# A two-layer post-norm decoder on one Trainium2 core: the first self-attention with two heads packed per matmul pair, its stacks re-laid and its loads re-ordered

## The chip, the cores and the metric

The kernel runs on one core of a Trainium2 chip, as one launch. The metric is the device time of one execution in microseconds. Five engines work side by side and meet through semaphores: TensorE (PE, with weight loads listed as PEld), VectorE (DVE), ScalarE (ACT), GpSimd (POOL) and SyncE (SP), which here only issues DMAs. An engine carries out its own instructions in the order in which they are written.

## The reference

Input is `x` (4 batches, 512 tokens, 128 channels), a context of 4 x 77 tokens, and the weights. Six sublayers follow each other, each as `x = layernorm(x + sublayer(x))`: self-attention, cross-attention, a spiking feed-forward, an RWKV-like recurrence, a rotated cross-attention and a mixture of experts. Only the first is touched by the change:

```python
def _L0_attn_ref(x, w_Q, w_K, w_V):            # 16 heads of 8 channels
    q, k, v = (x @ w).reshape(4, 512, 16, 8).transpose(0, 2, 1, 3)   # each with its own w
    scores = einsum('bhtd,bhsd->bhts', q, k) / sqrt(8)
    probs = softmax(scores, axis=-1)
    attn = einsum('bhts,bhsd->bhtd', probs, v)
    return attn.transpose(0, 2, 1, 3).reshape(4, 512, 128)
```

So each of the 64 (batch, head) pairs has a 512 x 512 score matrix with a contraction over 8 channels, and the softmax subtracts the maximum of each of its rows.

## The kernel before

**Stacks.** The scores are wanted at fp32 quality from bf16 matmuls. Queries and keys are projected in fp32 (`proj`), then cut into three bf16 parts (ACT copies the high part, DVE subtracts, ACT copies the middle part, DVE subtracts: semaphores `q_hi`, `q_res`, `q_mid`, `q_lo`, and the same for `k`). SP then builds a stack for a batch: six DMAs for the queries into `q_st` and six for the keys into `k_st` (a view of `arena`), 128 KB each, one for each product of parts that is kept (`SLOTS` is 6). A stack fills 6 x 8 = 48 partitions; each head has 512 columns. The rows from 48 up are zero in `q_st` and one in `k_st`. Both stacks have room for two batches (`b % 2`), so batch 2 waits until batch 0 has been used.

**Two score matmuls.** For each head the scores are made twice. In "a" (`kind == "a"`, four per head) they come out with queries on the partitions, contraction over 125 rows; a DVE reduction over 512 columns takes the negative maximum of each query (`max_t`). For eight heads of a batch (a unit, `HALF`) PE turns the 32 columns of maxima (`max`), ACT and DVE cut them into three bf16 parts, and SP writes these by three DMAs into rows 125 to 127 of `q_st` (semaphore `m_dma0` to `m_dma7`). In "b" (`b_first` and `b`, four chunks of keys per head) the scores come out again with keys on the partitions, contraction over all 128 rows; since those three rows meet ones in `k_st`, the maximum is subtracted by the matmul itself. One ACT instruction takes the exponential of two such banks.

**Values.** `pv_first` and `pv` multiply the exponentials with the values in fp32, four heads at once in four 32-column strips of the PE array; ACT copies the sum (`copy`), PE turns it and DVE divides (`norm`), and once a batch is done comes the layer norm (`ln_a` on DVE, POOL and ACT, `ln_b`).

**Order.** The generator `self_steps` writes one list of steps, and every engine walks through that list and takes its own part. Step k (0 to 127) holds up to two "a", the two "b" of one exponential, and every second step a `pv`. The "a" run 24 steps ahead. Banks 4, 5 and 7 of PSUM take "a", `max`, `norm` and projections in turn (`ROUND`), banks 0 to 3 take "b", bank 6 takes `pv`. At steps 100, 104, 108 and 116 (`EARLY`) the first projections of the cross-attention are pulled in, and SP builds their stacks with 24 and then 6 and 6 DMAs (`cross_stack`).

**Loads.** SP's queue starts with all loads, 17 DMAs, and goes on with the stacks of batches 0 and 1. At the start POOL sets `q_st` to zero and DVE sets `k_st` to one.

Of the kernel before, what the change touches and what calls it, by code (L numbers as in the profile page):

```python
# [42 lines left out]
ROUND = (4, 5, 7)  # L43
HALF = NH // 2
# [11 lines left out]
def transformer(nc, d):  # L56
    ctx = ExitStack()
    with ctx:
        def sb(name, shape, dt=F32):
# [35 lines left out]
        max_p = sb("max_p", [HALF, 2, 3, SEQ], BF16)  # L95
        max_r = sb("max_r", [HALF, SEQ])

# [12 lines left out]
            k_res q_lo k_lo a_s a_max m_t m_hi m_res m_mid m_lo st exp pv ot ott attn ln_mv ln_rs ln_x ln_g  # L110
# [45 lines left out]
        k_st = arena[:, 8192:].bitcast(BF16).rearrange("p (u h q) -> p u h q", u=2, h=NH)  # L156
# [76 lines left out]
        def self_steps():  # L233


            made = 0
            yield ("proj", 0)
            yield ("stack", 0)
            yield ("proj", 1)
            yield ("stack", 1)  # L240
            n_a, late = NB * NH * TB, None
            for k in range(NB * NH * 2):
                if k in (16, 40):
                    yield ("proj", 2 if k == 16 else 3)
                if k in (32, 64):
                    yield ("stack", 1 + k // 32)
                if k in EARLY:
                    yield ("cross", EARLY.index(k))
                ahead = []
                if late is not None:  # L250
                    ahead.append(("max", late))
                    late = None
                while made < min(n_a, 2 * k + 48):
                    ahead.append(("a", made))
                    made += 1
                    if made % (HALF * TB) == 0:
                        late = made // (HALF * TB) - 1
                        if k == 0:
                            ahead.append(("max", late))
                            late = None  # L260
                ahead.insert(1 if k > 0 else len(ahead), ("b_first", k))
                yield from ahead
# [137 lines left out]
        N_SMALL = 13  # L400
# [3 lines left out]
        def _(sp):  # L404
            sp.dma_start(x_f[:, 0, :], d["x_f"][:, 0, :]).then_inc(S["load_x"], 16)
            sp.dma_start(mats[:, 0:3, :], d["mats"][:, 0:3, :]).then_inc(S["load_x"], 16)
            sp.dma_start(x_f[:, 1:NB, :], d["x_f"][:, 1:NB, :]).then_inc(S["load_x1"], 16)
            sp.dma_start(cols[:, :], d["cols"]).then_inc(S["load_s"], 16)
            sp.dma_start(mats[:, len(MATS) - 1, :], d["mats"][:, len(MATS) - 1, :]).then_inc(S["load_s"], 16)
            sp.dma_start(ctx_f[:, :], d["ctx_f"]).then_inc(S["load_s"], 16)  # L410
            sp.dma_start(x_t[:, :, :], d["x_t"]).then_inc(S["load_s"], 16)
            sp.dma_start(mask[:, :, :], d["mask"]).then_inc(S["load_s"], 16)
            sp.dma_start(rope_q[:, :, :], d["rope_q"]).then_inc(S["load_s"], 16)
            sp.dma_start(rope_k[:, :, :], d["rope_k"]).then_inc(S["load_s"], 16)
            sp.dma_start(router[:, :], d["router"]).then_inc(S["load_s"], 16)
            sp.dma_start(b2[:, :], d["b2"]).then_inc(S["load_s"], 16)
            sp.dma_start(tri[:, :], d["tri"]).then_inc(S["load_s"], 16)
# [19 lines left out]
            for kind, i, banks in self_attention():  # L437
                if kind == "stack":
                    sp.wait_ge(S["q_lo"], i + 1)
                    sp.wait_ge(S["setup"], 1 + i % 2)  # L440
                    if i >= 2:
                        sp.wait_ge(S["st"], NH * 2 * (i - 1))
                    stacks(q_st, i, parts[:, 2 * (i % 2)], Q_PART)
                    sp.wait_ge(S["k_lo"], i + 1)
                    sp.wait_ge(S["setup_dve"], 1 + i % 2)
                    stacks(k_st, i, parts[:, 2 * (i % 2) + 1], K_PART)
# [8 lines left out]
                elif kind == "max":  # L455
                    b, h0 = unit(i)
                    sp.wait_ge(S["m_lo"], i + 1)
                    for j in range(3):
                        at = MAX_ROW + j
                        sp.dma_start(q_st[at:at + 1, b % 2, h0:h0 + HALF, :], max_p[:, i % 2, j, :])\  # L460
                          .then_inc(S[f"m_dma{i}"], 16)
# [1233 lines left out]
```

## Time and profile before

| | us |
|---|---|
| runs | 1022.97, 1028.90, 1029.11; median 1028.9 |
| span of the profiled execution | 1023.7 |
| its own time | lies among the runs: the span is 0.7 above the fastest run, 5.2 below the median |
| first self-attention, start to its last layer norm | about 0 to 352 |
| its "a" matmuls begin | 40.8 |
| its "b" matmuls and exponentials begin | 73.1 and 73.8 |
| waits of PE for stacks of batches 2 and 3 | 5.8 and 8.6 |
| wait of PE for the last unit's maxima | 6.0 |

The profile is of one execution. A busy share counts instructions on an engine; overlapping instructions are counted once. A timeline row gives the start, the time covered, the engine, the line of the kernel, the instruction with output and inputs, a count where several were merged, and in brackets how long the engine had been idle before it and what released it. `PEclk` is the clock that TensorE was granted: 1.00 is 2.4 GHz, 0.50 is 1.2 GHz. The names `ps`, `q_st` and `arena` stand for the PSUM banks, the query stacks and the key stacks: `ps<-q_st,arena` is a "b" matmul, `ps<-arena,q_st` an "a" (the moving operand comes first), `ps<-arena,v_aug` a `pv`.

### The profile page before, as it was taken

What the parts mean: (1) busy time and instruction counts of PE and PEld (TensorE: products, weight loads), DVE (VectorE), ACT (ScalarE), POOL (GpSimd) and SP (SyncE); (2) the same over time, 40 slices, a digit from 0 to 9 for tenths busy, and PEclk for the clock granted to TensorE, in tenths of its full rate; (3) what the DMA queues carried; (4) which work ended last, traced back from release to release, by engine and by line L of the source; (5) the groups of instructions that cost most, each with busy time, mean ns of one, the idle gap of its engine ahead of it and who ended that gap; (6) DMA issues with size and microseconds to landing.
All of it is one profiled execution on the core that took longest, in us unless ns stands there. A gap on an engine that the chain in (4) does not pass through costs nothing.

```text
span 1023.7 us, 10437 instructions
## 1 busy us (share of the span) xinstructions
PE 633.1 (62%) x3583; PEld 329.2 (32%) x3604; DVE 620.5 (61%) x1267; ACT 449.2 (44%) x810; POOL 190.6 (19%) x255
## 2 busy tenths in 40 slices
PE   2488886858875668786552332331565585439993
PEld 1012222212221256553441221220333342337652
DVE  4387774766750477622877889877544343973543
ACT  2016564646664546554231644552243353024553
POOL 3000000000000244403432324312100001450121
PEclk8559997989997769887775555555677798668997
DMA  8500041050023220000000300020211200000000
GB/s 294 92 15 1 2 51 13 2 63 0 2 36 46 31 31 1 2 1 1 0 1 8 11 0 0 1 31 1 32 18 20 32 3 0 1 1 1 1 21 21
DMA packets 24900, 22.73 MB, mean 22 GB/s; under 512 B 8704, under 2 KB 24072, under 8 KB 24592
## 3 DMA queue, kind: packets, MB, share of 16 engines
q1 hardware_dynamic: 24848, 22.06, 13.2%
q8 instruction: 29, 0.48, 0.2%
q14 instruction: 23, 0.19, 0.1%
HBM read 7.08 MB, written 1.05 MB: 8 GB/s over the span
## 4 chain that ended last, share of the span: by engine, by line
PE 37%; DVE 28%; ACT 11%; issue 8%; DMA 7%; SPq 5%; POOL 3%; ACTq 0%; DVEq 0%; POOLq 0%
PE ps L517 29%; DMA arena<-parts 5%; PE ps L524 5%; DVE max_t L1156 3%; SPq L427 3%; ACT x_t L852 3%; PE ps L637 2%; SPq L434 2%; DVE ln_st L1113 1%; DVE arena L1425 1%; DVE arena L1211 1%; DMA q_st<-max_p 1%; DVE arena L1271 1%; DVE arena L1442 1%; DVE arena L1204 1%
## 5 line engine op out<-in xcount | busy, mean ns | idle before, releaser
L1156 DVE TENSOR_REDUCE max_t<-ps 128x1 f32<-128x512 f32 x256 | 159.1, 681 | 66.4 <-PE ps L517 66.3
L517 PE MATMUL ps<-arena,q_st 125*128 125x512 bf16 (+2 forms) x768 | 143.1, 297 | 85.0 <-DMA arena<-parts 42.6
L909 ACT ACTIVATE arena<-ps 128x1024 f32<-128x1024 f32 x128 | 128.8, 1024 | 95.8 <-PE ps L517 92.8
L1537 POOL TENSOR_TENSOR ln_rs<-ln_mv,consts 128x4 f32<-128x4 f32 x32 | 7.6, 239 | 628.6 <-DVE ln_mv L1116 628.5
L517 PE MATMUL ps<-arena,v_aug 128*32 128x512 f32 (+1 forms) x768 | 107.7, 634 | 26.7 <-ACT o_f L915 16.5
L517 PE MATMUL ps<-q_st,arena 128*128 128x512 bf16 (+1 forms) x299 | 109.6, 404 | 8.1 <-DMA q_st<-max_p 6.0
L517 PEld LDWEIGHTS ps<-arena,q_st 125*128 125x128 bf16 (+1 forms) x768 | 53.0, 110 | 188.7 <-DVE max_t L1156 72.5
L517 PE MATMUL ps<-mats,arena 128*128 128x128 f32 x544 | 77.3, 296 | 14.2 <-POOL arena L1605 12.5
L517 PEld LDWEIGHTS ps<-mats,arena 128*128 128x128 f32 x544 | 69.9, 205 | 24.6 <-DVE arena L1230 12.6
L524 PE MATMUL ps<-mats,x_t 128*128 128x128 f32 x80 | 20.0, 397 | 82.3 <-ACT x_t L852 82.3
L852 ACT ACTIVATE x_t<-ln_in,ln_rs 128x128 f32<-128x128 f32 x96 | 39.5, 485 | 35.9 <-POOL ln_rs L1540 35.9
L967 ACT ACTIVATE arena<-ps 77x1024 f32<-77x1024 f32 x32 | 32.4, 1020 | 48.8 <-PE ps L517 48.8
L524 PE MATMUL ps<-mats,arena 128*128 128x128 f32 x64 | 17.7, 433 | 57.8 <-DVE arena L1359 31.1
L517 PE MATMUL ps<-x_f,mats 128*128 128x512 f32 x72 | 47.5, 799 | 5.5 <-DMA mats<-in_mats 5.0
L637 PE MATMUL ps<-mats,arena 128*77 128x128 f32 x256 | 42.3, 323 | 8.9 <-ACT arena L927 4.8
L517 PEld LDWEIGHTS ps<-q_st,arena 128*128 128x128 bf16 (+1 forms) x320 | 32.6, 108 | 36.4 <-ACT arena L909 9.7
L1554 POOL TENSOR_TENSOR arena<-arena 128x1232 f32<-128x1232 f32 x16 | 36.0, 2247 | 43.0 <-DVE arena L1211 43.0
L524 PEld LDWEIGHTS ps<-mats,x_t 128*128 128x128 f32 x80 | 12.8, 198 | 91.0 <-ACT x_t L852 90.9
L1271 DVE TENSOR_REDUCE arena<-ps 128x6 f32<-128x462 f32 (+1 forms) x48 | 24.7, 578 | 27.8 <-PE ps L517 27.6
L637 PEld LDWEIGHTS ps<-mats,arena 128*77 128x77 f32 x256 | 35.2, 177 | 14.9 <-ACT arena L933 7.7
L517 PEld LDWEIGHTS ps<-arena,v_aug 128*32 128x32 f32 (+1 forms) x768 | 16.2, 110 | 66.2 <-issue 25.1
L1029 ACT ACTIVATE arena<-arena,consts,tok 128x128 f32<-128x128 f32 x64 | 26.4, 491 | 18.7 <-DVE tok L1382 18.7
(210 smaller groups left out, 1141.3 us busy)
## 6 DMA issues: line engine op xcount, KB each, us to landing
q_st<-parts SPq DMA_DIRECT2D x72, 128.0 KB
arena<-parts SPq DMA_DIRECT2D x24, 128.0 KB
mats<-in_mats SPq DMA_DIRECT2D x1, 2688.0 KB, 14.4
x_t<-in_x_t SPq DMA_DIRECT2D x1, 1024.0 KB
out_x<-x_t SPq DMA_DIRECT2D x16, 64.0 KB, 1.6
rows<-in_rows SPq DMA_DIRECT2D x1, 960.0 KB
arena<-parts SPq DMA_DIRECT2D x48, 19.2 KB
x_f<-in_x_f SPq DMA_DIRECT2D x1, 768.0 KB, 5.3
```

Of the source, the lines that this page charges most:

```text
L427: sp.dma_start(t[at:at + HD, b % 2, :, :], src[:, part_of[s], :])\
L434: sp.dma_start(t[at:at + HD, b // 2, :, :], parts[:, n % 4, part_of[s], columns:columns + width])\
L517: return nc.tensor.matmul(out, lhs, rhs, start=start, stop=stop, **k)
L524: last = nc.tensor.transpose(out[:, t * P:(t + 1) * P], src[:, t, :], ident)
L637: last = nc.tensor.transpose(out[0:CTX, tt * P:(tt + 1) * P], zs[:, b % 2, tt, 4 * t + j, :], ident)
L852: nc.scalar.activation(out[:, t, :], ln_in[:, u, t, :], ACT.Identity, scale=ln_rs[:, u, t, 1:2], bias=ln_rs[:, u, t, 3:4])\
L909: nc.scalar.activation(e_buf[:, g % 2, hh, :, :], ps[:, 2 * (i % 2):2 * (i % 2) + 2, :], ACT.Exp, scale=SCALE).then_inc(S["exp"], 1)
L967: nc.scalar.activation(e_c[:, g % 2, j:j + 2, :], ps[0:CTX, bank:bank + 2, :], ACT.Exp, scale=SCALE).then_inc(S["c_exp"], 1)
L1029: nc.scalar.activation(shifted_q[:, u, t * P:(t + 1) * P], weighed[:, u, t * P:(t + 1) * P], ACT.Identity, scale=tok[:, u, 5, t:t + 1], bi ...
L1156: nc.vector.tensor_reduce(max_t[:, u % 2, r % TB, r // TB:r // TB + 1], ps[:, banks[0], :], AX_X, ALU.max, negate=True).then_inc(S["a_max" ...
L1271: nc.vector.tensor_reduce(cm_t[:, b % 2, t, lo:hi], ps[:, banks[j], 0:(hi - lo) * CTX].rearrange("p (h k) -> p h k", k=CTX), AX_X, ALU.max ...
L1554: nc.gpsimd.tensor_tensor(z, z, x_mx[:, n % 2, :].unsqueeze(2).to_broadcast([P, NH, CTX]), ALU.subtract).then_inc(S["x_sub"], 1)
```

## The change

**Pairs.** Two heads now share the partitions. A stack of one head still has 48 rows, followed directly by the three rows of its maximum (51 in all); of two neighbouring heads the first lies on partitions 0 to 50, the second on 64 to 114 (`pair_last` sorts the weights' columns on the host). An "a" or "b" is now a pair of matmuls of 48 or 51 rows, one at partition 0 and one at partition 64, into two banks. The number of matmuls and of columns stays the same, and so do the 256 reductions and the 128 exponentials. `q_st` and `k_st` hold all four batches, so no batch waits for another's room, and the zeros in `q_st` are not needed; POOL now sets the ones.

**DMAs.** A stack is 24 DMAs of 64 KB (it was 12 of 128 KB). For batch 0 the 12 for the keys are issued by ACT, between its work for batches 0 and 1. A unit's maxima go out in two DMAs of three rows (it was three of one row).

**Maxima.** POOL cuts them into three parts before PE turns them, in bf16 and 24 rows at once, and one ACT copy follows; it was four fp32 turns, two ACT copies and two DVE subtractions after. PE's turn stands two steps behind the last "a" of its unit.

**Order.** Projections go one at a time; those of batches 2 and 3 stand at steps 4, 6, 8 and 24, 26, 28 (`LATER`; it was 16 and 40), their stacks at steps 6 and 26 (it was 32 and 64). Twelve small loads and the large load of weights are issued behind the stacks of batch 1.

```diff
+LATER = (4, 6, 8, 24, 26, 28)
...
+        q_pr = q_st[:, :, :, :].rearrange("p u (b h) q -> p (u b) h q", b=2)
+        k_pr = arena[:, 8192:].bitcast(BF16).rearrange("p (b h q) -> p b h q", b=NB, h=HALF)
+        def paired(t, b, rows_, j, p, lo, hi):
+            return t[64 * j:64 * j + rows_, b, p, lo:hi]
...
+            n_a = NB * HALF * TB
+            for k in range(n_a):
+                if k in LATER:
+                    yield ("proj", 6 + LATER.index(k))
+                if k in (LATER[1], LATER[4]):
+                    yield ("stack", 2 + LATER.index(k) // 3)
...
+                if k == 0:
+                    for i in range(18):
+                        yield ("a", i)
+                    yield ("max", 0)
+                    made = 18
+                while due and due[0][0] <= k:
+                    yield ("max", due.pop(0)[1])
+                while made < min(n_a, k + 24):
+                    yield ("a", made)
+                    made += 1
+                    if made % (HALF * TB // 2) == 0:
+                        due.append((k + 2, made // (HALF * TB // 2) - 1))
...
+        def stacks(queue, t, b, src, part_of):
+            for s in range(SLOTS):
+                for j in range(2):
+                    at = 64 * j + s * HD
+                    queue.dma_start(t[at:at + HD, b, :, :], src[64 * j:64 * j + 64, part_of[s], :])\
+                        .then_inc(S[f"stack_dma{b}"], 16)
...
                 if kind == "stack":
                     sp.wait_ge(S["q_lo"], i + 1)
-                    sp.wait_ge(S["setup"], 1 + i % 2)
-                    if i >= 2:
-                        sp.wait_ge(S["st"], NH * 2 * (i - 1))
...
+                    stacks(sp, q_pr, i, parts[:, 2 * (i % 2)], Q_PART)
+                    if i > 0:
+                        sp.wait_ge(S["k_lo"], i + 1)
+                        sp.wait_ge(S["k_ones"], i + 1)
+                        stacks(sp, k_pr, i, parts[:, 2 * (i % 2) + 1], K_PART)
+                    if i == 1:
+                        small_loads()
...
+                    for j in range(2):
+                        at = 64 * j + STACK
+                        sp.dma_start(q_pr[at:at + 3, b, h0:h0 + TB, :], max_p[12 * j:12 * j + 12, i % 2, :])\
                           .then_inc(S[f"m_dma{i}"], 16)
...
+                    for j in range(2):
+                        out = take(banks[j], ("a_max", 2 * i + j + 1))
+                        mm(out, paired(q_pr, b, STACK, j, p, t * P, t * P + P), paired(k_pr, b, STACK, j, p, 0, SEQ))\
+                            .then_inc(S["a_s"], 1)
...
+                    if i % 16 == 0:
+                        pe.wait_ge(S[f"m_dma{i // 16}"], 32)
+                    for j in range(2):
+                        out = take(2 * (i % 2) + j, ("exp", i + 1))
+                        last = mm(out, paired(k_pr, b, STACK + 3, j, p, c * P, c * P + P),
+                                  paired(q_pr, b, STACK + 3, j, p, 0, SEQ))
+                    last.then_inc(S["st"], 1)
...
+                elif kind == "stack" and i == 0:
+                    act.wait_ge(S["k_lo"], 1)
+                    act.wait_ge(S["k_ones"], 1)
+                    stacks(act, k_pr, 0, parts[:, 1], K_PART)
...
+                elif kind == "max":
...
+                    pool.wait_ge(S["a_max"], HALF * TB * (i + 1))
+                    if i >= 2:
+                        pool.wait_ge(S["m_t"], i - 1)
+                    after(nc.gpsimd.tensor_copy(hi, of))
+                    after(nc.gpsimd.tensor_tensor(left, of, hi, ALU.subtract))
+                    after(nc.gpsimd.tensor_copy(mid, left))
+                    nc.gpsimd.tensor_tensor(lo, left, mid, ALU.subtract).then_inc(S["m_s"], 1)
```

Where the instructions now stand shows best in three places. The first is SP's queue from the last load of the old order to the fourth stack; `parts` are the sources of stacks, `max_p` the maxima, `mats<-in_mats 128x5376` the large load of weights. Before:

```order
L421 DMA mats<-in_mats 128x5376
L427 DMA q_st<-parts 8x16x512 x6
L427 DMA arena<-parts 8x16x512 x6
L427 DMA q_st<-parts 8x16x512 x6
L427 DMA arena<-parts 8x16x512 x6
L460 DMA q_st<-max_p 1x8x512 x9
L427 DMA q_st<-parts 8x16x512 x6
L427 DMA arena<-parts 8x16x512 x6
L460 DMA q_st<-max_p 1x8x512 x6
```

Three units of maxima (nine DMAs) stood ahead of the stack of batch 2. The same place in the changed kernel, from the stack of batch 1's keys on:

```order
L439 DMA mats<-in_mats 128x5376
L471 DMA q_st<-max_p 3x4x512 x2
L415 DMA q_st<-parts 8x8x512 x12
L415 DMA arena<-parts 8x8x512 x12
L471 DMA q_st<-max_p 3x4x512 x2
L415 DMA q_st<-parts 8x8x512 x12
L415 DMA arena<-parts 8x8x512 x12
L471 DMA q_st<-max_p 3x4x512 x10
```

Now the maxima of unit 0 stand behind the large load, those of unit 1 behind the 24 DMAs of batch 2, and those of unit 2 behind the 24 of batch 3.

The second place is PE's list in the middle of the attention, two steps with the `pv` behind them. Before:

```order
L517 MATMUL ps<-arena,q_st 128x512
L517 MATMUL ps<-q_st,arena 128x512
L517 MATMUL ps<-arena,q_st 128x512
L517 MATMUL ps<-q_st,arena 128x512
L517 MATMUL ps<-arena,q_st 128x512
L517 MATMUL ps<-q_st,arena 128x512
L517 MATMUL ps<-arena,q_st 128x512
L517 MATMUL ps<-q_st,arena 128x512
L517 MATMUL ps<-arena,v_aug 32x512 x4
```

And in the changed kernel:

```order
L528 MATMUL ps<-arena,q_st 128x512 x2
L528 MATMUL ps<-q_st,arena 128x512 x2
L528 MATMUL ps<-arena,q_st 128x512 x2
L528 MATMUL ps<-q_st,arena 128x512 x2
L528 MATMUL ps<-arena,v_aug 32x512 x4
```

The count is the same; "a" and "b" no longer alternate one by one but two by two, each two at partitions 0 and 64.

The third place is POOL's list around its first arithmetic instruction; `ISA` is an instruction that the program places ahead of the first subtraction or addition. Before:

```order
L1529 CAST ident_b<-mats 128x128
L1537 ISA
L1537 TENSOR_TENSOR ln_rs<-ln_mv,consts 128x4
```

And in the changed kernel:

```order
L1545 CAST ident_b<-mats 128x128
L1571 CAST max_s<-max_t 128x8x4
L1572 ISA
L1572 TENSOR_TENSOR max_r<-max_t,max_s 128x32
L1573 CAST max_s<-max_r 128x8x4
L1574 TENSOR_TENSOR max_s<-max_r,max_s 128x8x4
```

The four POOL operations of a unit now come between its last reduction and PE's turn, and `ISA` stands inside those of unit 0.

## Rows read from the trace of the kernel before

**Rows 1.** The page's first line: span of the profiled execution.
```profile
span 1023.7 us, 10437 instructions
```

**Rows 2.** Windows: stretch, length, busy us of each engine, clock, DMA share, GB/s.
```profile
41.00:73.00 32.00, 28.81 (x52) 5.51 (x52) 29.09 (x49) 1.19 (x2) 0.00 (x0) 0.50 0.25 44
247.73:260.51 12.78, 11.76 (x67) 3.65 (x66) 10.38 (x19) 8.35 (x9) 0.00 (x0) 1.00 0.01 1
0.00:358.00 358.00, 251.68 (x1229) 79.51 (x1250) 213.43 (x380) 171.66 (x213) 20.16 (x27) 0.86 0.25 46
```

**Rows 3.** Lines by form, 0 to 352 us: busy, mean | idle before.
```profile
L1156 DVE TENSOR_REDUCE max_t<-ps 128x1 f32<-128x512 f32 x256 | 159.1, 681 | 66.4 <-PE ps L517 66.3
L909 ACT ACTIVATE arena<-ps 128x1024 f32<-128x1024 f32 x128 | 128.8, 1024 | 95.8 <-PE ps L517 92.8 <-remote 2.6
L517 PE MATMUL ps<-arena,q_st 125*128 125x512 bf16 x256 | 109.6, 437 | 54.7 <-DMA arena<-parts 42.6 <-DVE max_t L1156 8.0 <-DVE rest L1144 1.9
L517 PE MATMUL ps<-q_st,arena 128*128 128x512 bf16 x235 | 88.6, 396 | 7.6 <-DMA q_st<-max_p 6.0 <-ACT arena L909 1.0 <-issue 0.4
L517 PE MATMUL ps<-arena,v_aug 128*32 128x512 f32 x512 | 72.1, 637 | 16.6 <-ACT o_f L915 16.5 <-ACT arena L909 0.2
```

**Rows 4.** Timelines of PE and ACT: start, length, instruction, [idle before].
```profile
255.06 1.07 PE L517 MATMUL ps<-arena,v_aug 128*32 128x512 f32 x8 [0.87 <-ACT o_f L915]
...
260.51 1.02 ACT L909 ACTIVATE arena<-ps 128x1024 f32<-128x1024 f32 x1 [1.01 <-PE ps L517]
...
276.05 1.94 ACT L909 ACTIVATE arena<-ps 128x1024 f32<-128x1024 f32 x2 [1.01 <-PE ps L517]
```

**Rows 5.** Timelines, DVE and POOL: one maximum's residues, one small POOL operation.
```profile
85.98 0.68 DVE L1164 TENSOR_TENSOR max_r<-ps,max_p 8x512 f32<-8x512 f32 x1 [1.30 <-ACT max_p L901]
...
87.34 0.68 DVE L1167 TENSOR_TENSOR max_p<-max_r,max_p 8x512 bf16<-8x512 f32 x1 [0.68 <-ACT max_p L903]
...
148.82 0.20 POOL L1539 TENSOR_TENSOR ln_rs<-ln_mv,ln_rs 128x4 f32<-128x4 f32 x1
```

**Rows 6.** Timelines, start: last key residue, first reductions, first transposed scores.
```profile
11.09 0.69 DVE L1147 TENSOR_TENSOR parts<-rest,parts 128x512 bf16<-128x512 f32 x1 [0.68 <-ACT parts L889]
...
41.47 19.23 DVE L1156 TENSOR_REDUCE max_t<-ps 128x1 f32<-128x512 f32 x32 [21.08 <-PE ps L517]
...
73.14 0.63 PE L517 MATMUL ps<-q_st,arena 128*128 128x512 bf16 x1 [0.22 <-issue]
```

**Rows 7.** SyncE's queue: issuing time of loads and stacks.
```profile
8.11 0.43 SPq L421 DMA_DIRECT2D mats<-in_mats  x1
...
132.72 3.95 SPq L427 DMA_DIRECT2D q_st<-parts  x6
...
300.10 3.87 SPq L434 DMA_DIRECT2D q_st<-parts  x6
304.00 2.05 SPq L460 DMA_DIRECT2D q_st<-max_p  x3
```

**Rows 8.** Windows: DMA share and rate in three stretches.
```profile
4.00:20.00 16.00, 7.64 (x24) 4.43 (x24) 9.69 (x10) 5.49 (x10) 6.11 (x5) 0.88 1.05 419
20.00:55.00 35.00, 14.18 (x25) 2.57 (x25) 13.92 (x24) 0.00 (x0) 0.00 (x0) 0.50 0.55 89
134.00:158.00 24.00, 16.42 (x86) 5.88 (x86) 17.45 (x35) 13.26 (x17) 1.62 (x4) 0.96 0.57 65
```

**Rows 9.** Timelines, PE and DVE: batch 2's query projection, its last residue.
```profile
146.34 1.12 PE L517 MATMUL ps<-x_f,mats 128*128 128x512 f32 x2
...
149.75 0.69 DVE L1147 TENSOR_TENSOR parts<-rest,parts 128x512 bf16<-128x512 f32 x1 [0.69 <-ACT parts L889]
```

**Rows 10.** PE's timeline: three waits for a DMA.
```profile
160.29 1.03 PE L517 MATMUL ps<-arena,q_st 125*128 125x512 bf16 x2 [5.80 <-DMA arena<-parts]
...
230.99 1.04 PE L517 MATMUL ps<-arena,q_st 125*128 125x512 bf16 x2 [8.62 <-DMA arena<-parts]
...
316.09 1.89 PE L517 MATMUL ps<-q_st,arena 128*128 128x512 bf16 x4 [6.00 <-DMA q_st<-max_p]
```

More of the change, by code:

```diff
@@ L233, in self_steps @@
         def self_steps():
-            made = 0
-            yield ("proj", 0)
+            made, due = 0, []
+            for w in range(3):
+                yield ("proj", w)
             yield ("stack", 0)
-            yield ("proj", 1)
+            for w in range(3, 6):
+                yield ("proj", w)
             yield ("stack", 1)
[L241 to L246, printed above, removed]
+            n_a = NB * HALF * TB
[4 more added lines that the diff above has]
+                    yield ("stack", 2 + LATER.index(k) // 3)
                 if k in EARLY:
                     yield ("cross", EARLY.index(k))
[L249 to L254, printed above, removed]
-                    made += 1
[L256 to L262, printed above, removed]
+                if k == 0:
[7 more added lines that the diff above has]
+                    yield ("a", made)
+                    made += 1
+                    if made % (HALF * TB // 2) == 0:
+                        due.append((k + 2, made // (HALF * TB // 2) - 1))
                 g, hh = k // 4, k % 4
@@ L411, in _ @@
[L411 to L417, printed above, removed]
@@ L456, in _ @@
                     b, h0 = unit(i)
[L457 to L460, printed above, removed]
+                    sp.wait_ge(S["m_c"], i + 1)
+                    for j in range(2):
+                        at = 64 * j + STACK
+                        sp.dma_start(q_pr[at:at + 3, b, h0:h0 + TB, :], max_p[12 * j:12 * j + 12, i % 2, :])\
                           .then_inc(S[f"m_dma{i}"], 16)
@@ L564, in _ @@
                 elif kind == "a":
-                    u, r = divmod(i, HALF * TB)
-                    b, h0 = unit(u)
-                    h, t = h0 + r // TB, r % TB
+                    u, r = divmod(i, HALF * TB // 2)
+                    b, p0 = unit(u)
+                    p, t = p0 + r // TB, r % TB
                     if r == 0:
-                        pe.wait_ge(S[f"stack_dma{b}"], 16 * 2 * SLOTS)
-                    out = take(banks[0], ("a_max", i + 1))
-                    mm(out, tall(q_st, b, MAX_ROW, h, t * P, t * P + P), tall(k_st, b, MAX_ROW, h, 0, SEQ))\
-                        .then_inc(S["a_s"], 1)
+                        pe.wait_ge(S[f"stack_dma{b}"], 16 * 4 * SLOTS)
@@ L690, in rotated @@
                         pe.wait_ge(S["c_mx"], 3 * TB * (i + 1))
-                        out = take(banks[0], ("m_res", 2 * NB + i + 1))
+                        out = take(banks[0], ("m_res", i + 1))
                         for t in range(TB):
```

218 lines of the change are left out of this document (107 added, 111 removed).

## The prediction

> **What bounds the kernel now.** I read the page for the span first [rows 1], then windows, to see how much of it the change can reach: only the first 352 us or so. In that stretch no engine is busy throughout [rows 2]; what limits it changes, so I split it with the timelines.
>
> - 0 to 73 us, start. The key residue of batch 0 is there at 11.8 (11.09 + 0.69), but the first reduction starts at 41.5, and the first "b" at 73.1, after 48 "a" [rows 6]. The windows say why [rows 8]: up to 20 us the loads fill the DMA engines; then stacks move at 89 GB/s with just over half of the engines busy.
> - Steps 0 to 100. One cycle of eight steps takes 12.78 us, of which PE is busy 11.76, DVE 10.38, ACT 8.35 [rows 2]. PE is nearly the bound; once per cycle it waits for ACT's copy of bank 6 [rows 4]. The next cycle, with a maximum in it, takes 276.05 - 260.51 = 15.5 [rows 4]: DVE stands idle 1.30 and 0.68 us around two subtractions of 0.68 [rows 5]. Sixteen steps thus cost 28.3 us.
> - PE waits 5.8 us for the stack of batch 2, 8.6 for that of batch 3, and 6.0 for the last unit's maxima [rows 10].
>
> **The change, part by part.** b(k) is the pair of step k.
>
> *Start.* Of the loads only some 1.3 MB (by their shapes) now come before batch 0's stacks; at 419 GB/s [rows 8] that is 3 us, done before the residues are. The 24 DMAs hold the same 1.57 MB as 12 did. At 89 GB/s they take 17.7 us from about 10.5, so "a" starts near 29. Had ACT's queue engines of its own, the keys would be bound by their issue alone: a stack's DMA costs SP 0.66 (3.95 for six) whatever its size (0.65 at 300.10 too) [rows 7], and if ACT pays the same, 12 cost 7.9, to 19.7, and "a" would start near 23. The windows cannot tell, for only SP issued. I take 29. The Trainium skill, "DMA: Bandwidth & Descriptors", section "Issuing engines are not separate DMA queues", says that all issuers run on the same 16 engines and a second one saves issue time alone: by it 29, not 23; no run so far shows it.
>
> Then 48 reductions at 19.23 / 32 = 0.60 [rows 6] end at 58. But b(0) also needs the maxima of unit 0, whose DMAs stand behind batch 1's stacks and all small loads. ACT is free at 19.7, batch 1's query parts follow 3 us later; SP issues 24 DMAs x 0.66 = 15.8 and 13 loads x 0.43 [rows 7], until 44. In the queue: batch 1's data to 28.2 + 17.7 = 46, then 5.8 MB of loads (by their shapes) at 419 GB/s, 13.8, to 60; the maxima land near 62. The four POOL operations (0.20 each [rows 5], with gaps about 1.2) and `ISA`, which no row prices, lie in the 9 us between the last reduction of the unit (29 + 19 = 48) and 58; below that they cost nothing, above it they come on top. So b(0) at 62 in place of 73.1: **-11**. Ends: 58, if only the reductions count (-15), and 75, if the stacks move at the 65 GB/s of batch 2 [rows 8] (1.57 MB then take 24.2, twice, so 10.5 + 48.4 + 13.8 + 2; +2).
>
> *Pace of steps 0 to 100.* "a" runs at DVE's pace, a bank at a time, so I count its PE time in full. In "b" both matmuls are released together. If the two halves of the array work side by side, a pair costs 0.22 (half of 0.44; four "b" in a row at low clock took 1.89, so 0.47 each [rows 10], and half of that at the full clock), and PE's part of a cycle falls from 11.8 by 8 x 0.22 to 10.0. No row shows two row groups side by side; the nearest is `pv`, where eight records of 0.64 cover 1.07 [rows 3, 4]: column strips do overlap. The Trainium skill, "TensorE: Matmul & The Clock Gate", Part 3, measured four 32-row tiles at 3.07 times the speed of one after the other; by it the pair overlaps too. DVE is then the bound: 10.38 a cycle. The wait for the copy stays (DVE cannot run further ahead than three banks), some 1.4 with the hand-overs behind `pv`: 11.8. A cycle with a maximum loses its two DVE subtractions and their waits; I leave 1.0 for PE's turn and the bank that it holds: 12.8. Sixteen steps: 24.6 for 28.3, and 100 / 16 x 3.7 = **-23**. Ends: DVE's floor, 2 x 10.4 (-47); no overlap, 12.8 + 13.8 (-11). The projections stay; they only move.
>
> *Waits.* Steps 40 and 72 no longer wait for stacks: -14.4. But the maxima of units 1 and 2 now stand behind 24 DMAs each. Batch 2's query projection at step 4 (62 + 6) needs 4.1 us to its last residue (146.34 to 150.44 [rows 9]), so its stack starts at 72; at 65 GB/s it drains until 96.3 (issuing, 15.8, ends sooner). Before, the maxima issued at 304.0 behind six stack DMAs (0.79 MB, to 312 at 65 GB/s) were there at 316.1 [rows 7, 10]; with 3 us for that, unit 1's land at 99. b(16), which needs them, would be due at 62 + 16 x 1.54 + 4 for the three projections (1.12 each [rows 9], and hand-overs) = 90.6: wait 8. Likewise batch 3: step 24 at 111, stack from 115 to 139.6, maxima at 142.6, b(32) due at 127.6: wait 15. Sum 23 - 14.4 = **+9**. Ends: at 89 GB/s the waits are 2 and 7 (-5); +14 with another 5.
>
> *Steps 100 to the end.* The 24 + 6 DMAs of the cross-attention still stand ahead of the last unit's maxima, and b(112) came 16.0 us after the six began to issue (300.10 to 316.09 [rows 7, 10]); the 24 before them take another 24 x 0.66. So b(112) stays some 33 us behind step 100, whatever the pace. The last 16 steps have no "a" and get nearer to ACT's 1.02 [rows 3]: **-4** (0 to -6).
>
> *At no cost:* POOL's memsets and DVE's missing ones lie in the start's DMA time. The loads of the small tensors are wanted at step 38 at the earliest. Behind 352 us nothing changes.
>
> **Sum.** 1023.7 - 11 - 23 + 9 - 4 = 994.7: **995 us**. The profiled execution is 5.2 below the median of the runs; I add nothing for that.
>
> **The rivals.**
>
> 1. *PE falls behind in the slow clock (slower).* From 41 to 73 us PE was granted 0.50, though busy 28.8 of 32, fed one "a" at a time by DVE [rows 2]; the changed kernel is fed by DVE throughout, with half the rows per matmul. At 1.2 GHz sixteen steps cost 32 x 0.43 + 16 x 0.43 + 8 x 2.0 + 1.8 = 38 in place of 28.3: 100 / 16 x 10 = +62, less 11, plus 9, less 4: 1080. It decides from 33 of the 100 steps on (13.6 lost per 16 against a gain of 28). Against it: `pv` is fp32 work that at 1.2 GHz makes PE the bound, hence busy throughout, and after each wait of rows 10 the full clock came back. 7%.
> 2. *The pairs do not overlap.* For it: no row shows it. Pace -11 in place of -23: 1007. 13%.
> 3. *The new waits do not come.* The stacks run at 89 GB/s in mid-kernel as at the start, and DVE is kept at its floor: -11 - 45 - 5 - 4 = 959. For it: the rate did differ; against: 65 held for 24 us [rows 8]. 18%.
> 4. *The start gives nothing.* 65 GB/s from the start, or `ISA` above 9 us: +2 in place of -11, and the waits 5 longer: 1013. 13%.
>
> My forecast has 49%. Its own range is 978 to 1006.
>
> **Numbers.** The range runs from 959 (rival 3) over rivals 2 and 4 to 1016, and leaves out rival 1 and the edges. About 1% is what a measurement here can tell: 1018.6 and 1039.2. Faster: 49 + 18 + 12 + a little over half of rival 4 = 79%; within 1%: the rest of 4 and mixtures, 12%; slower: rival 1 and what I have not seen, 9%.
>
> **What would show it.** "a" starting near 29 and "b" near 62, with PE released by the maxima and not by DVE; in mid-kernel, pairs of "b" starting within some tens of ns of each other and a cycle near 11.8; PE waiting for `q_st<-max_p` before b(16) and b(32), some 8 and 15 us, and none for a stack at steps 40 and 72; a clock near 1.00 between the waits. I am wrong if the waits are absent, if "b" matmuls of a pair start 0.2 apart, or if the time from step 100 to b(112) shrinks.

## The result and the profile after

The changed kernel takes 1012.2 us (median of four runs, 1009.9 to 1014.6), the kernel before 1029.0 in the same job: a ratio of 0.985, 95% interval 0.981 to 0.990. The profiled execution is 15.7 us shorter than that of before, where 29 were forecast. The page's first line [rows 1]:

```profile
span 1008.0 us, 10509 instructions
```

The start of the exponential of a step (`arena<-ps`, L927 of the changed kernel) is a clock for the loop. Read from ACT's timeline of both kernels, in us; the last column is the change's gain (-) or loss (+) in that stretch:

| Stretch | Before | After | Difference |
|---|---|---|---|
| to step 0 | 73.81 | 72.23 | -1.6 |
| steps 0 to 8 | 10.29 | 22.75 | +12.5 |
| steps 8 to 24 | 35.06 | 27.17 | -7.9 |
| steps 24 to 32 | 15.54 | 25.48 | +9.9 |
| steps 32 to 40 | 17.38 | 14.23 | -3.2 |
| steps 40 to 80 | 95.65 | 72.05 | -23.6 |
| steps 80 to 100 | 35.50 | 32.05 | -3.5 |
| steps 100 to 127 | 57.46 | 56.31 | -1.2 |

So the change gains 41 us and gives 22 back in the two stretches that hold batch 2's and batch 3's projections. A further 2.7 us are lost behind the self-attention, in code that did not change.

Windows of the changed kernel: the start in five pieces [rows 8], then steps 0 to 8, 24 to 32 and 80 to 96 (columns as in [rows 2]):

```profile
4.00:20.00 16.00, 8.08 (x24) 4.87 (x24) 2.68 (x4) 2.80 (x5) 6.14 (x6) 0.90 0.43 101
20.00:40.00 20.00, 6.86 (x13) 1.14 (x13) 9.25 (x15) 2.79 (x5) 0.00 (x0) 0.50 0.58 76
40.00:56.00 16.00, 15.73 (x32) 3.02 (x31) 15.84 (x28) 0.57 (x1) 0.93 (x4) 0.50 1.08 122
56.00:68.00 12.00, 5.34 (x9) 0.85 (x9) 6.47 (x11) 0.00 (x0) 0.00 (x0) 0.50 0.91 350
...
72.23:94.98 22.75, 18.49 (x61) 4.62 (x57) 11.73 (x19) 10.88 (x13) 0.00 (x0) 0.58 0.32 47
122.15:147.63 25.48, 19.10 (x83) 5.35 (x85) 13.57 (x23) 10.83 (x15) 0.93 (x4) 0.71 0.46 63
233.91:258.65 24.74, 21.30 (x141) 5.01 (x141) 20.79 (x37) 17.58 (x20) 0.94 (x4) 1.00 0.01 2
```

From 40 to 56 us the DMA engines are full and move only 122 GB/s: the small loads run beside batch 1's stacks. In steps 0 to 8 neither DVE (11.7 of 22.8) nor ACT (10.9) is the bound, and PE is not full.

PE's timeline of the changed kernel, its first "a", the waits for maxima [rows 10], and two pairs of "b" and "a" from mid-kernel (number of instructions at the end):

```profile
32.78 1.03 PE L528 MATMUL ps<-arena,q_st 48*128 48x512 bf16 x3 [19.91 <-DMA arena<-parts]
...
71.58 0.61 PE L528 MATMUL ps<-q_st,arena 51*128 51x512 bf16 x2 [10.25 <-DMA q_st<-max_p]
...
146.91 0.61 PE L528 MATMUL ps<-q_st,arena 51*128 51x512 bf16 x2 [3.26 <-DMA q_st<-max_p]
...
241.96 0.39 PE L528 MATMUL ps<-arena,q_st 48*128 48x512 bf16 x2
242.19 0.38 PE L528 MATMUL ps<-q_st,arena 51*128 51x512 bf16 x2
...
297.62 1.04 PE L528 MATMUL ps<-q_st,arena 51*128 51x512 bf16 x4 [4.06 <-DMA q_st<-max_p]
```

Two matmuls of a pair take 0.38 us together, about what one took before (0.396 on average [rows 3]): they overlap. No wait for a stack is left at steps 40 and 72, but b(0) waits 10.25 us. The lines by form of the changed kernel [rows 3] say the same of the whole: 256 records of 0.428 cover 67.8 us.

```profile
L1171 DVE TENSOR_REDUCE max_t<-ps 128x1 f32<-128x512 f32 x256 | 158.9, 683 | 58.8 <-PE ps L528 58.8
L927 ACT ACTIVATE arena<-ps 128x1024 f32<-128x1024 f32 x128 | 130.0, 1025 | 81.4 <-PE ps L528 79.2
L528 PE MATMUL ps<-q_st,arena 51*128 51x512 bf16 x256 | 67.8, 428 | 18.2 <-DMA q_st<-max_p 17.6 <-ACT arena L927 0.5
```

Where b(0)'s wait comes from stands in SyncE's queue: unit 0's maxima are issued behind batch 1's stacks and 13 loads, one of which took 5.72 us to issue [rows 7: 0.43]. The maxima were ready at 55.23 (ACT's copy, 54.66 + 0.57) and issued at 56.66, so the slow issuing cost 1.4 us; the rest of the wait, to 71.58, is the transfer itself, queued behind the data of the loads, as the first run below bears out.

```profile
31.06 8.25 SPq L415 DMA_DIRECT2D arena<-parts  x12
39.35 0.64 SPq L427 DMA_DIRECT2D x_t<-in_x_t  x1
...
48.79 5.72 SPq L436 DMA_DIRECT2D iota<-in_iota  x1
...
54.66 0.57 ACT L919 COPY max_p<-ps 24x512 bf16<-24x512 bf16 x1 [29.79 <-PE ps L592]
...
56.66 1.57 SPq L471 DMA_DIRECT2D q_st<-max_p  x2
```

And where steps 0 to 8 go, in the timeline of PE, ACT and DVE around one projection, that of step 4:

```profile
75.56 2.07 PE L528 MATMUL ps<-x_f,mats 128*128 128x512 f32 x2
...
77.67 0.59 ACT L906 CAST parts<-ps 128x512 bf16<-128x512 f32 x1 [0.98 <-PE ps L528]
...
78.29 0.69 DVE L1159 TENSOR_TENSOR rest<-ps,parts 128x512 f32<-128x512 f32 x1 [1.95 <-ACT parts L906]
79.01 0.62 ACT L908 CAST parts<-rest 128x512 bf16<-128x512 f32 x1 [0.76 <-DVE rest L1159]
79.04 0.61 PE L528 MATMUL ps<-arena,q_st 48*128 48x512 bf16 x1 [0.43 <-DVE rest L1159]
...
79.66 0.69 DVE L1162 TENSOR_TENSOR parts<-rest,parts 128x512 bf16<-128x512 f32 x1 [0.68 <-ACT parts L908]
80.27 2.48 DVE L1171 TENSOR_REDUCE max_t<-ps 128x1 f32<-128x512 f32 x4
81.01 0.60 PE L528 MATMUL ps<-arena,q_st 48*128 48x512 bf16 x1 [1.37 <-DVE max_t L1171]
```

The engines take turns: PE 2.07, ACT 0.59, DVE 0.69, ACT 0.62, DVE 0.69. The reductions of the step stand behind DVE's two subtractions, and PE has no free bank until they run. In the four query and key projections of steps 4 to 28, DVE stands idle for 13.7 us ahead of its subtractions, waiting for ACT (1.95 + 3.54 + 1.68 + 3.82 for the first copies, 4 x 0.68 for the second).

### The profile page after: what moved, and what is told of

The parts are those of the page before. It is cut to its first block, busy times and chain, and to the rows that moved or that the text cites. A ratio compares the mean times of both kernels' runs of the same rounds, so it can differ in the third digit from the quotient of the medians.

```text
span 1008.0 us, 10509 instructions
## 1 busy us (share of the span) xinstructions
PE 623.2 (62%) x3604; PEld 309.8 (31%) x3604; DVE 602.8 (60%) x1249; ACT 445.9 (44%) x802; POOL 198.3 (20%) x289
## 4 chain that ended last, share of the span: by engine, by line
PE 36%; DVE 30%; ACT 11%; issue 8%; SPq 6%; POOL 4%; DMA 3%; ACTq 1%; DVEq 0%; POOLq 0%
PE ps L528 28%; PE ps L535 4%; DVE max_t L1171 3%; DMA q_st<-max_p 3%; ACT x_t L865 3%; PE ps L650 2%; SPq L415 2%; SPq L445 2%; DVE ln_st L1131 2%; DVE arena L1434 1%; ACT arena L927 1%; DVE arena L1220 1%; DVE arena L1213 1%; DVE arena L1280 1%; DVE arena L1451 1%
## 5 line engine op out<-in xcount | busy, mean ns | idle before, releaser
L528 PE MATMUL ps<-arena,q_st 48*128 48x512 bf16 (+2 forms) x768 | 127.3, 302 | 74.7 <-issue 22.1
L927 ACT ACTIVATE arena<-ps 128x1024 f32<-128x1024 f32 x128 | 130.0, 1025 | 81.4 <-PE ps L528 79.2
L528 PE MATMUL ps<-arena,v_aug 128*32 128x512 f32 (+1 forms) x768 | 114.7, 672 | 24.5 <-ACT o_f L933 14.2
L528 PEld LDWEIGHTS ps<-arena,q_st 48*128 48x128 bf16 (+1 forms) x768 | 47.2, 108 | 183.6 <-DVE max_t L1171 88.3
L528 PE MATMUL ps<-q_st,arena 51*128 51x512 bf16 (+1 forms) x320 | 88.5, 428 | 18.7 <-DMA q_st<-max_p 17.6
L985 ACT ACTIVATE arena<-ps 77x1024 f32<-77x1024 f32 x32 | 32.4, 1020 | 50.9 <-PE ps L528 50.9
L528 PE MATMUL ps<-x_f,mats 128*128 128x512 f32 x72 | 51.3, 852 | 4.8 <-DMA mats<-in_mats 4.8
L650 PE MATMUL ps<-mats,arena 128*77 128x128 f32 x256 | 39.4, 305 | 11.2 <-ACT arena L951 6.1
L650 PEld LDWEIGHTS ps<-mats,arena 128*77 128x77 f32 x256 | 32.3, 164 | 17.1 <-ACT arena L951 9.7
```

Of the source, the lines that this page charges most:

```text
L528: return nc.tensor.matmul(out, lhs, rhs, start=start, stop=stop, **k)
L650: last = nc.tensor.transpose(out[0:CTX, tt * P:(tt + 1) * P], zs[:, b % 2, tt, 4 * t + j, :], ident)
L927: nc.scalar.activation(e_buf[:, g % 2, h0:h0 + 2, r % 2, :], ps[:, 2 * (i % 2):2 * (i % 2) + 2, :], ACT.Exp, scale=SCALE).then_inc(S["exp" ...
L985: nc.scalar.activation(e_c[:, g % 2, j:j + 2, :], ps[0:CTX, bank:bank + 2, :], ACT.Exp, scale=SCALE).then_inc(S["c_exp"], 1)
```

## The experiments

Times of a run are its median and the ratio to the kernel before in its job, with the 95% interval. Steps are read as above.

| Kernel | Step 0 at | 0 to 8 | 8 to 16 | 16 to 24 | 24 to 32 | 40 to 80 |
|---|---|---|---|---|---|---|
| changed | 72.23 | 22.75 | 12.46 | 14.71 | 25.48 | 72.05 |
| loads late | 61.85 | 22.76 | 12.66 | 14.72 | 25.36 | 74.08 |
| projections in the gap | 73.47 | 12.94 | 13.78 | 14.72 | 25.29 | 73.19 |
| grouped | 72.49 | 16.16 | 22.72 | 14.89 | 17.45 | 70.59 |
| keys on SP | 72.78 | 21.96 | 12.67 | 14.38 | 23.43 | 70.57 |
| PE fed | 72.65 | 22.58 | 12.67 | 14.72 | 25.68 | 70.57 |
| split | 71.97 | 19.87 | 14.69 | 12.72 | 17.90 | 72.74 |
| late and split | 62.09 | 20.18 | 14.76 | 12.72 | 18.87 | 71.54 |
| late and grouped | 61.77 | 16.37 | 22.58 | 14.90 | 17.44 | 70.58 |
| and stacks behind maxima | 61.87 | 16.14 | 13.20 | 12.40 | 19.70 | 69.63 |
| and groups split | 61.99 | 17.45 | 12.42 | 12.40 | 16.22 | 71.75 |
| the same, keys on SP | 63.17 | 16.78 | 12.41 | 12.07 | 16.23 | 70.62 |

**The loads behind unit 0's maxima.**

```diff
-                    if i == 1:
-                        small_loads()
...
+                    if i == 0:          # behind the two DMAs of "max"
+                        small_loads()
```

> The changed kernel, with the thirteen loads issued behind unit 0's maxima and not ahead of them. Theory A (the maxima of unit 0 stand in SP's queue and in the DMA rings behind the loads): the first transposed scores start at 61 to 62 us in place of 71.6, and the whole gets 7 to 10 us shorter, unless the loads then delay the maxima of unit 1. Theory B (the lost time lies in a PE that runs the first 16 steps at 1.2 GHz): the first scores also start earlier, but still at the low clock, and the steps 0 to 16 take 35 us as before.

1003.3 us, ratio 0.976 (0.972 to 0.980). Step 0 comes 10.4 us earlier, and PE no longer waits there: the maxima are issued at 55.31, and each load then takes about 0.4 us to issue.

```profile
55.31 1.57 SPq L469 DMA_DIRECT2D q_st<-max_p  x2
56.93 0.42 SPq L427 DMA_DIRECT2D x_t<-in_x_t  x1
...
61.16 0.43 SPq L436 DMA_DIRECT2D iota<-in_iota  x1
```

So the place of the loads in the one queue, ahead of the maxima, made the wait. Steps 0 to 32 are unmoved, so their loss has another cause.

**Batch 2's projections in b(0)'s wait.** 
```diff
-LATER = (4, 6, 8, 24, 26, 28)
+LATER = (24, 26, 28)
...
+                if k == 0:                       # ahead of b(0)
+                    for w in range(6, 9):
+                        yield ("proj", w)
```

> The changed kernel, with batch 2's three projections between the last early maximum matmul and the first transposed scores, where PE, DVE and ACT wait 10 us for the maxima of unit 0; batch 3's stay at steps 24, 26, 28. Theory A (a projection costs 3 to 4 us a piece, because DVE waits in its order for ACT's two copies and PE then for DVE's banks): steps 0 to 8 take 12 to 13 us in place of 22.8 and the whole is 8 to 10 us shorter. Theory B (low clock): steps 0 to 8 lose only the projections' own 2 us each and still take 16 us or more; 3 to 6 us shorter.

1006.3 us, ratio 0.978 (0.972 to 0.984). Steps 0 to 8 fall from 22.75 to 12.94, at a granted clock of 0.50 throughout:

```profile
72.80:85.80 13.00, 12.97 (x50) 2.31 (x51) 8.56 (x14) 8.08 (x8) 0.00 (x0) 0.50 0.41 107
```

So these 10 us come with the projections; the low clock alone does not make them, since the steps without a projection ran at 1.2 GHz from end to end. But the clock is not free there: PE is busy 12.97 of 13.00 us, and in the kernel before the same steps, with 48 matmul records against 50 here, took 10.29 at 0.98:

```profile
73.81:84.10 10.29, 10.17 (x48) 2.88 (x46) 9.51 (x17) 7.97 (x8) 0.00 (x0) 0.98 0.01 2
```

The whole gains some 7 us by the ratios, not the 8 to 10 expected; b(0) itself comes 1.2 us later, though PE still waits 5.83 us for the maxima: the three projections took idle time.

**The key stacks of batch 0 on SP.**

```diff
-                    if i > 0:
-                        sp.wait_ge(S["k_lo"], i + 1)
+                    sp.wait_ge(S["k_lo"], i + 1)
...
-                elif kind == "stack" and i == 0:
-                    act.wait_ge(S["k_lo"], 1)
-                    act.wait_ge(S["k_ones"], 1)
-                    stacks(act, k_pr, 0, parts[:, 1], K_PART)
```

> The changed kernel, with batch 0's key stacks issued by SP behind the query stacks, as in the other batches. Theory A (a second issuer only saves issue time, the stacks are bound by the DMA engines): the first maximum matmuls start within 1 us of 32.8, ACT is free 9 us earlier, the whole within 2 us of the changed kernel. Rival: ACT's queue brought its own engines or a faster rate, and the maximum matmuls start 4 us or more later.

1009.0 us, ratio 0.982 (0.978 to 0.986). The first "a" is 0.8 us later than with two issuers:

```profile
33.61 1.03 PE L527 MATMUL ps<-arena,q_st 48*128 48x512 bf16 x3 [21.29 <-DMA arena<-parts]
```

The second queue gives the start 0.8 us of its 33 and the kernel nothing that these runs can tell.

**PE kept fed in b(0)'s wait.** The results of the added matmuls are overwritten.

```diff
+                    if i == 0:                   # ahead of b(0)'s wait for m_dma0
+                        for n in range(24):
+                            mm(ps[:, n % 4, :], paired(k_pr, 0, STACK, n % 2, 0, 0, P),
+                               paired(q_pr, 0, STACK, n % 2, 0, 0, SEQ))
```

> The changed kernel, with 24 more 48-row matmuls on PE (into the four banks of the transposed scores, overwritten later) between the last early maximum matmul and the wait for unit 0's maxima, some 10 us at the low clock. Theory A: the clock is at 1.00 when the first transposed scores start, which shortens steps 0 to 16 by 2 to 5 us, since the chain of a projection is ACT's and DVE's. Theory B (the low clock is what costs in steps 0 to 16): those steps come down from 35 to 27 us or less, the whole by 8 us or more. If 48-row matmuls alone do not bring the clock up, it stays at 0.50 in the gap.

1011.3 us, ratio 0.985 (0.979 to 0.991). The 24 took 5.72 us (10 had been expected) and left 5.04 of the wait; the clock stayed at 0.50 to 94 us, and the steps took what they had taken. It neither raised the clock nor priced it.

**Three projections together.**

```diff
-                if k in LATER:
-                    yield ("proj", 6 + LATER.index(k))
+                if k in (8, 28):
+                    for w in range(3):
+                        yield ("proj", 6 + w + 3 * (k == 28))
+                    yield ("stack", 2 + (k == 28))
```

> Changed kernel, but the three projections of batch 2 stand together at step 8 (its stacks right behind them) and those of batch 3 together at step 28, in place of one each at steps 4, 6, 8 and 24, 26, 28. Theory A (a projection alone stops the loop: PE, ACT, DVE, ACT, DVE take turns on it, and the next step stands behind; three in a row overlap with each other): steps 0 to 8 take 13 us (22.75 in the changed kernel), 8 to 16 some 17 (12.5), steps 24 to 32 some 20 (25.5); whole 1002 to 1007 us. Rival B (what costs is the work itself, 2 us of PE and 2 x 1.2 us of ACT and DVE for each, wherever it stands): steps 0 to 16 stay at 35 us and 24 to 32 at 25; whole 1012 us.

1007.6 us, ratio 0.983 (0.976 to 0.989). Steps 24 to 32 fall to 17.45. Of these 8 us, 3.3 are the wait for unit 2's maxima, which is gone, and the clock in them rose from 0.71 to 1.00; what the turns alone are worth is not separated. In the first group the expectation of the parts was off, and the first 16 steps together are no shorter (38.9 against 35.2): steps 0 to 8 hold the group already (16.16), and steps 8 to 16 take 22.72, because now the wait for unit 1's maxima shows:

```profile
110.66 0.61 PE L528 MATMUL ps<-q_st,arena 51*128 51x512 bf16 x2 [6.09 <-DMA q_st<-max_p]
```

**A projection taken apart.**

```diff
-                    act.wait_ge(S[w + "_res"], b + 1)
-                    nc.scalar.copy(parts[... 1 ...], rest[...])      # in "proj"
+                elif kind == "mid":                                  # one step later
+                    act.wait_ge(S[w + "_res"], b + 1)
+                    nc.scalar.copy(parts[... 1 ...], rest[...])
...
+                if k in LATER:                                       # behind the "a" of the step
+                    yield ("rest", 6 + LATER.index(k))
+                if k - 1 in LATER:
+                    yield ("low", 6 + LATER.index(k - 1))
```

> Changed kernel, but a projection of batch 2 or 3 is taken apart: PE's matmul and ACT's first copy stay where they are, DVE's first subtraction comes behind that step's reductions, ACT's second copy and DVE's second subtraction one step later (and the projection of step 26 goes to 27). The work is the same. Theory A (the turns that one projection takes through PE, ACT, DVE, ACT, DVE stop the loop): steps 0 to 8 take 15 to 17 us (22.75), 24 to 32 some 17 (25.5), so that the predicted waits for the maxima of units 1 and 2 ahead of steps 16 and 32 begin to show; whole 998 to 1006 us. Rival B (PE at the low clock, 2 us for each projection, is what costs): steps 0 to 8 stay over 20 us, whole 1010 to 1013 us.

999.6 us, ratio 0.973 (0.967 to 0.979). The work is the same, the turns are not: steps 24 to 32 fall to 17.90, near the 17 of theory A, again without the wait of 3.3 and at a higher clock (0.90). Steps 0 to 8 fall only to 19.87, where A said 15 to 17; there the clock is low and PE's own part of a projection takes 2.07 us, and how much of the rest is that this run does not tell. The wait for maxima at step 16 shows with 1.85 us. Batch 3's stack stands behind unit 2's maxima here, since its projection went to 27, and step 32 does not wait.

**Late loads with the split, and with the groups.** Both are the edits above put together.

> The split of the projections together with the 13 small loads issued behind unit 0's maxima. Theory A: step 0 starts at 62 us (72.2 in the changed kernel), steps 0 to 16 take some 28 us; if the predicted waits for the maxima are real, step 16 or 32 waits (the stacks of batches 1 to 3 keep their pace of 75 GB/s, and the loads now move beside them), and a good part of what the steps gain goes into these waits: whole 992 to 1000 us. Rival (the waits never come): 988 us or less. Rival B (low clock): as with the loads alone, 1003 us.

> The grouped projections (steps 8 and 28) together with the 13 small loads behind unit 0's maxima. Theory A: step 0 at 62 us, steps 0 to 16 in 30 us, 24 to 32 in 20; whole 993 to 999 us. Rival B (the work itself costs, wherever it stands): 1003 us, as with the loads alone.

990.6 us, ratio 0.965 (0.958 to 0.972), and 993.8, 0.968 (0.963 to 0.974). The two gains add up, though with the split steps 0 to 16 take 34.9 us, not the 28 expected, and of the waits for maxima only 1.95 us at step 16 come. With the groups they take 39.0, where 30 were expected: step 16 waits 5.96 us for maxima, and SP's queue of that kernel shows the order:

```profile
76.53 7.92 SPq L415 DMA_DIRECT2D q_st<-parts  x12
84.55 8.27 SPq L415 DMA_DIRECT2D arena<-parts  x12
92.86 1.54 SPq L469 DMA_DIRECT2D q_st<-max_p  x2
```

**The stacks behind the maxima.** At these steps unit 1's and unit 2's maxima have been issued.

```diff
-                    yield ("stack", 2 + (k == 28))       # at steps 8 and 28
+                if k in (11, 31):
+                    yield ("stack", 2 + (k == 31))
```

> The grouped projections and the late loads, and in addition SP issues the stacks of batch 2 at step 11 and those of batch 3 at step 31, behind the maxima of units 1 and 2 instead of ahead of unit 1's. Theory A (a unit's maxima wait behind the 24 stack DMAs on SP): the 5.96 us that PE waited for them ahead of step 16 go, steps 8 to 16 take 16 to 17 us (22.6 with the stacks ahead), whole 987 to 990 us. Rival (the 6 us only covered work that PE was late with): steps 8 to 16 stay over 20 us, whole 993 us.

987.7 us, ratio 0.965 (0.959 to 0.971). The wait is gone and steps 8 to 16 take 13.20 (16 to 17 were expected): the order on SP was its cause. The gain of the whole over the run before (0.968) is within the intervals. Steps 16 to 24 gain 2.5 as well. Both kernels' windows of steps 16 to 24 and 24 to 32, first with the stacks ahead, then behind:

```profile
100.70:115.60 14.90, 13.58 (x69) 2.51 (x65) 9.47 (x17) 8.46 (x9) 0.00 (x0) 0.72 0.01 2
115.62:133.06 17.44, 14.14 (x85) 4.39 (x84) 12.97 (x23) 11.91 (x15) 0.93 (x4) 1.00 0.21 36
```

```profile
91.20:103.60 12.40, 10.23 (x69) 2.35 (x68) 10.40 (x19) 8.57 (x9) 0.00 (x0) 1.00 0.58 78
103.61:123.31 19.70, 16.66 (x85) 4.70 (x84) 13.12 (x23) 11.91 (x15) 0.93 (x4) 0.83 0.28 45
```

The same 69 and 85 matmuls take 2.5 us more at 0.72 and 2.3 more at 0.83 than at 1.00. Steps 16 to 24, behind the wait of 6 us, were granted less, so the wait went with a loss beyond its own length; steps 24 to 32 were granted less in the other kernel, with no such wait, and gave most of it back.

**The groups split.**

```diff
+                if k in (8, 28):
+                    for part in ("proj", "rest"):
+                        for w in range(3):
+                            yield (part, first + w)
+                if k in (9, 29):
+                    for w in range(2):
+                        yield ("mid", first + w)        # and "low" behind the step's "a"
```

> As the run with the stacks behind the maxima, but each group of three projections is also taken apart: PE's three, ACT's first copies of all three and DVE's two first subtractions in the step, ACT's second copies and DVE's second subtractions a step later. Theory A (the turns between ACT and DVE are what a group still costs): steps 24 to 32 take 14 to 15 us (17.4 for a group that isn't taken apart), steps 8 to 16 some 14; whole 982 to 987 us. Rival (a group costs PE's 4 us and the three banks that it takes from the reductions): steps 24 to 32 stay at 17 us, whole as without the split.

982.3 us, ratio 0.960 (0.954 to 0.965), the fastest of all. Steps 24 to 32 fall to 16.22, against 17.44 for a whole group at the same clock of 1.00: these turns are worth 1.2 us of a group, and not the 3 expected; 16.2 - 12.4 = 3.8 us of its price stay. Against the run before, its own gain is within the intervals.

**The same, with the key stacks on SP.**

> As the run with the grouped and split projections, but the key stacks of batch 0 are issued by SP, not by ACT. If a second issuer gives nothing (the stacks landed 0.8 us later with SP alone in the changed kernel), step 0 starts within 1 us and the whole is the same within 3 us. Rival (ACT's 12 issues help once the loads are out of the way): step 0 starts 4 us later or more, whole 4 us longer.

983.2 us, ratio 0.961 (0.956 to 0.965): the same. Step 0 comes 1.2 us later (63.17), a little more than the 1 us expected, so ACT's issuing is worth no more than that once the loads are away.

## Why the prediction was right and wrong

*Start (-11; measured -1.6): failed.* The 48 reductions took 29 us as priced, but "a" began at 32.8 and not at 29, since the stacks moved at 76 GB/s and not 89. With the loads behind the maxima, where only the reductions count, b(0) comes at 60.9, not 58; that this is near the forecast's 62 is chance. What failed most is "5.8 MB of loads at 419 GB/s, 13.8": that rate was read where only loads ran [rows 8], while here the first 16 us ran beside stacks, at 122 GB/s. The engines were full, and the maxima, issued at 56.7, let PE go at 71.6, not 62. I had put the maxima in the right place in the queue and priced the queue wrongly. Of rival 4, the start that gives nothing came, but from neither of the causes that it named, and not its longer waits.

*Pace (-23 over 100 steps): the overlap was right, the size holds at the full clock alone.* Steps 80 to 96 take 24.74 against 24.6, and the pairs overlap, which rival 2 denied. The rule of "TensorE: Matmul & The Clock Gate", Part 3, of the Trainium skill, that row tiles run at once, holds here: two matmuls in 0.38. But 24.74 is the good case. In the first ten of the eleven runs above, the same steps took 25.85 to 26.16, a gain of 2.1 to 2.5 on 28.3 and not 3.7, at a lower clock; the groups split, for one:

```profile
205.94:232.10 26.16, 22.88 (x141) 5.13 (x141) 20.79 (x37) 17.55 (x19) 0.93 (x4) 0.93 0.01 2
```

Over all 100 steps the changed kernel gains 15.7; with the waits (-14.4 + 3.3) and the 11 us of the next paragraph taken out, some -16 of the -23 are left. The forecast sign of "a clock near 1.00 between the waits" failed in steps 0 to 8 and 24 to 32 (0.58 and 0.71).

*"The projections stay; they only move": failed, and this cost the most.* The same work in two groups of three (before) and in six pieces (after) does not cost the same. A piece stops the loop, because DVE's queue is in order and its reductions stand behind two waits for ACT. In steps 0 to 8 and 24 to 32 it costs 22.75 + 25.48 - 3.26 (wait for maxima) - 2 x 12.4 = 20 us, with what the lower clock there adds. The groups of the kernel before cost about 19.88 - 15.5 and 17.38 - 12.78, together at most 9 (steps 8 to 16, below, and 32 to 40, which hold part of a layer norm too; 15.5 and 12.78 are its eight steps with and without a maximum). So the term that the sum put at nothing measured some 11 at least.

```profile
84.10:103.98 19.88, 15.75 (x82) 5.52 (x84) 13.28 (x23) 12.35 (x17) 0.00 (x0) 1.00 0.00 1
```

I had used some 4 us for three projections to date b(16), but never put them in the sum. The gap run takes its part in steps 0 to 8 away, the group and split runs a part of that in steps 24 to 32. A low clock by itself does not explain it: steps 0 to 8 without a projection take 13 us at 0.50 (gap run), and steps 16 to 24 take 2.5 us more at 0.72 than at 1.00 (stacks ahead of and behind the maxima), against 10 us lost to projections in steps 24 to 32 at 0.71. How much of the 20 us the clock makes beside the turns no run separates.

*Waits (+9).* The 14.4 us at steps 40 and 72 went, as forecast. The new waits were 0 and 3.3 us instead of 8 and 15, though the mechanism was right: the projections made the steps late, so that the maxima were no longer late. (The 4.1 us of [rows 9] are batch 3's query projection, at step 40, not batch 2's; the piece at step 4 took 4.8, from 75.56 to 80.35.) Where the projections are cheaper the wait comes (6.1 and 5.96 us at step 16), and behind the maxima the stacks cost none. Two errors thus partly cancelled.

*Steps 100 to the end (-4; -1.2).* b(112) comes 32.4 us after step 100, as the 33 of the forecast. The last steps did not get faster in this execution, at a low clock: steps 112 to 127 are the same work in the changed kernel and in the run with the keys on SP, which was granted more.

```profile
298.30:322.30 24.00, 19.11 (x100) 4.23 (x102) 2.27 (x6) 16.61 (x20) 0.00 (x0) 0.75 0.19 25
```

```profile
294.90:315.70 20.80, 15.92 (x100) 3.75 (x102) 2.30 (x6) 16.51 (x20) 0.00 (x0) 0.90 0.21 27
```

*"Behind 352 us nothing changes": 2.7 us off.* The code is the same, the clock granted in single stretches is not. One such stretch, in the rotated attention, in the changed kernel and in the kernel before, loses 3.0 us; others lose and gain less:

```profile
831.20:848.50 17.30, 10.15 (x40) 6.00 (x40) 5.88 (x18) 3.41 (x9) 1.62 (x4) 0.74 0.00 0
```

```profile
849.90:864.20 14.30, 7.21 (x40) 4.35 (x40) 5.88 (x18) 3.36 (x8) 1.61 (x4) 0.95 0.00 0
```

What moves the clock there no run here shows.

*The second queue.* "a" at 29 was the choice over 23 for a second issuer; it came at 32.8, and 0.8 later with one. "DMA: Bandwidth & Descriptors", section "Issuing engines are not separate DMA queues", of the Trainium skill says that a second issuer saves issue time only; both runs on this agree.

*Against the sum.* To step 100 the forecast was -25 and the trace shows -17.3; steps 100 to 127 missed 2.8 more, and what lies behind 2.7: together the 13 us between 995 and 1008. To step 100, the start was 9.4 us worse than forecast, the projections 11 and the pace 7, the waits 20 better: that the total came so near is in part luck. So is its nearness to rival 2's 1007, since the pairs do overlap. Rival 1 (1080) did not come: PE was back at 1.00 by 96 us, though not for good. The chances do not add up as written: 49 + 18 + 12 and half of rival 4 is 86, not 79.

## What to carry to other kernels

Price a moved step by the turns it takes through in-order queues, not by its work: the same projections cost 20 us in six pieces (the lower clock there included) against at most 9 in two groups before, and three of them fitted into idle time at the start. A small transfer that is waited for goes ahead of bulk in its queue: two 12 KB DMAs behind 13 loads cost 10 us, and behind 24 stack DMAs 6. And a shorter loop exposes waits that a slower one hid, so after each gain look again at who waits: undoing three such places took the change from 0.985 to 0.960.

## What the runs showed of the hardware

- DMA engines that are full by share need not move much: 122 GB/s at a share of 1.08 with loads beside stacks, 350 at 0.91 behind them. Issuing one DMA can stall beside them: the load of `iota` took 5.72 us to issue there and 0.43 behind the maxima, in a stretch at 306 GB/s and a share of 0.86.
- Full work did not bring the full clock at once: from 56 to 68 us, in the run with late loads, PE was busy 12.00 of 12 us at 0.50, as it had been granted from 16 us on.
- Eight steps that keep PE busy 10.2 of 12.4 us at 1.00 take 14.9 at a mean of 0.72, behind a wait of 6 us. But 0.83 was also seen in steps 24 to 32 and 0.93 in steps 80 to 96 without such a wait, so a wait is not the only thing that brings the lower level; what else does stays open.
